# Cross-attention and a mixture of experts on one core: the last groups' sums taken apart, and the last group's network begun earlier

**Trace summary.** One profiled execution on the slowest core, in us unless ns is written; L12 is line 12 of the kernel. 1 busy time (PEld: TensorE's weight loads), 2 busy tenths in 40 slices (PEclk: granted clock), 3 DMA queues, 4 the chain that ended last, 5 costly groups with the idle time before them and its releaser, 6 DMA issues. The chain is left out here.

```text
span 463.6 us, 10177 instructions
## 1 busy us (share of the span) xinstructions
PE 422.5 (91%) x3116; PEld 378.9 (82%) x3116; DVE 291.3 (63%) x818; ACT 265.5 (57%) x475; POOL 247.5 (53%) x388
## 2 busy tenths in 40 slices
PE   5577999999999999999798799999999999999982
PEld 5465888888888888788576689999999999999862
DVE  2757875676755776556668267567667667667532
ACT  2436565665656656565632367667677677677520
POOL 6876478766777778666762014434434434433510
PEclk9969999999999999999999899999999999999997
DMA  7122221233222432182214503223233223221015
GB/s 244 51 69 83 83 90 50 83 94 106 64 67 80 106 106 60 69 234 77 81 58 138 159 13 95 62 86 87 67 83 91 60 82 91 65 77 35 24 31 158
DMA packets 35963, 40.13 MB, mean 87 GB/s; under 512 B 4038, under 2 KB 29384, under 8 KB 35920
## 3 DMA queue, kind: packets, MB, share of 16 engines
q1 hardware_dynamic: 30144, 26.49, 21.3%
q0 software_dynamic: 5344, 12.63, 7.6%
q10 hardware_dynamic: 432, 0.48, 0.4%
HBM read 24.60 MB, written 15.44 MB: 86 GB/s over the span
## 5 line engine op out<-in xcount | busy, mean ns | idle before, releaser
L521 POOL DMA_INDIRECT y<-row_buf,res x61 | 59.3, 973 | 96.5 <-DVE row_buf L961 86.9
L633 ACT CAST w_t<-w 128x1024 fp32r x82 | 85.3, 1044 | 14.6 <-issue 5.8
L483 POOL DMA_INDIRECT token_rows<-stage,pos x64 | 64.2, 1004 | 25.4 <-issue 23.2
L1240 PE MATMUL bank<-xh,w_t 128*128 128x256 f32 x240 | 72.1, 300 | 1.1 <-DVE sg L942 1.1
L641 ACT ACTIVATE sge<-bank 128x512 f32<-128x512 f32 x71 | 42.4, 598 | 48.9 <-PE bank L1242 46.6
L783 DVE TENSOR_TENSOR sg<-sge,bank 128x512 f32<-128x512 f32 x64 | 43.6, 682 | 41.4 <-ACT sge L569 20.3
L1242 PE MATMUL bank<-xh,w_t 128*128 128x256 f32 x240 | 67.0, 279 | 0.0
L1241 PE MATMUL bank<-xl,w_t 128*128 128x256 f32 x240 | 67.0, 279 | 0.0
L1112 PE MATMUL bank<-parts_s,w 128*128 128x512 f32 x128 | 58.7, 458 | 7.9 <-ACT sge L569 7.4
L569 ACT ACTIVATE sge<-bank 128x512 f32<-128x512 f32 x64 | 38.5, 601 | 45.2 <-PE bank L1114 43.7
L942 DVE TENSOR_TENSOR sg<-sge,bank 128x512 f32<-128x512 f32 x60 | 41.1, 686 | 33.8 <-ACT sge L641 33.7
(11 more groups left out here) (187 smaller groups left out, 858.0 us busy)
## 6 DMA issues: line engine op xcount, KB each, us to landing
res<-token_rows SPq DMA_DIRECT2D x30, 257.0 KB, 2.9
res<-x SPq DMA_DIRECT2D x16, 256.0 KB, 4.2
raw<-L_ffn_W SPq DMA_DIRECT2D x16, 256.0 KB, 3.9
cxT<-ctx_t SPq DMA_DIRECT2D x16, 154.0 KB, 3.2
res<-token_rows SPq DMA_DIRECT2D x11, 128.5 KB
token_rows<-padding SPq DMA_DIRECT2D x10, 128.5 KB, 3.0
token_rows<-stage,pos POOLq DMA_INDIRECT x64, 2.8
y<-row_buf,res POOLq DMA_INDIRECT x61, 2.7
```

The source lines that it names most:

```text
L483: nc.gpsimd.indirect_dma_start(rows, bass.IndirectOffsetOnAxis(ap=pos[g % 4][:, j:j + 1], axis=0), stage[g % STAGES][:, j * ROW:(j + 1) * ...
L521: nc.gpsimd.indirect_dma_start(out_rows, bass.IndirectOffsetOnAxis(ap=row_in[t.slot][:, j, 2 * D:ROW].bitcast(I32), axis=0), row_out[t.slo ...
L633: nc.scalar.copy(w12_t[t.slot % 2][:, w * 2 * F:(w + 1) * 2 * F], w12[:, bass.ds(e * (4 * F) + w * 2 * F, 2 * F)].bitcast(F32)).then_inc(T ...
L1240: mm(dst, hi, xh[q][:, :], start=True, stop=False)
```

**Timings so far.**

| what | value |
|---|---|
| time, median of 3 runs | 467.23 us (467.19 to 468.31) |
| profiled execution | 465.41 us, its span 463.6 us |
| mean granted TensorE clock | 0.976 |
| TensorE matmul busy | 422.5 us (91%) |
| DVE, ACT, GpSimd busy | 291.3, 265.5, 247.5 us |
| DMA, mean over the span | 87 GB/s |

**Computes.**

```python
def geglu(x, w1, w2, w3):
    return jax.nn.gelu(x @ w1, approximate=False) * (x @ w2) @ w3

x = x + xattn(ctx, ctx, layernorm(x), Wk, Wq, Wv, Wo, bq, bv, bo)
xf = layernorm(x).reshape(-1, C)
shared = geglu(xf, w1s, w2s, w3s)
idx = argmax(xf @ Wg, axis=-1)
final = sum over e of where((idx == e)[:, None], geglu(xf, W1[e], W2[e], W3[e]), 0.0)
x = x + (shared + final).reshape(B, T, C)
```

**Patch.** The sums of groups 12 to 15 come back in three ways. Groups 12 and 13 (512 KB) are added into `y` by one DMA that GpSimd issues with `accum_op=add`, straight from `res`. Group 14 is read into `y_near`, added by GpSimd and stored from ACT's queue. Group 15 is read into `y_last`, added by DVE, and stored in two halves. All three start when the last scatters have landed, and the reads no longer wait for each other. FFN 15 alternates between two pairs of banks, (2, 3) and (0, 4), and its first step is put into the last tile: TensorE's `up(60)` stands between that tile's transposes and its `r_down`, DVE's `inner(60)` between `s_turned` and `r_out`, and the transposes of the last tile no longer wait for `r_out` of the tile before.

```diff
@@ tiles and banks
-        y_part = spent[:, 0:LATE * G * D]
+        y_near, y_last = spent[:, 0:G * D], spent[:, G * D:2 * G * D]
+        def shared_banks(n):
+            at = UP_BANKS[0] if n >= NK * (NG - 1) and n % 2 else UP_BANKS[1]
+            return bank[at[0]], bank[at[1]]
@@ sync (after the waits for the last scatters)
-            sp.dma_start(y_part[:, cut:].rearrange("p (b d) -> p b d", d=D), out_v[:, last, :]).then_inc(T.y_read, 16)
-            sp.wait_ge(T.y_read, 16)
-            sp.dma_start(y_part[:, 0:cut].rearrange("p (b d) -> p b d", d=D), out_v[:, first, :]).then_inc(T.y_read, 16)
-            sp.wait_ge(T.y_based, 2)
-            sp.dma_start(out_v[:, first, :], y_part[:, 0:cut].rearrange("p (b d) -> p b d", d=D)
-                         ).then_inc(T.y_stored, 16)
+            sp.dma_start(b4(y_last), out_v[:, group(NG - 1), :]).then_inc(T.y_read_last, 16)
+            sp.dma_start(b4(y_near), out_v[:, group(NG - 2), :]).then_inc(T.y_read_near, 16)
...
             store(0, 2)
-            store(3, 1)
-            sp.wait_ge(T.y_stored, 4 * 16)
+            store(2, 2)
+            sp.wait_ge(T.y_stored, 3 * 16)
+            sp.wait_ge(T.y_added, 16)
@@ gpsimd
             run_routed(pool, slot)
 
+            for r in range(RING):
+                pool.wait_ge(scattered[r], landed(r, TILES // RING) + (16 if r == (TILES - 1) % RING else 0))
+            pool.wait_ge(T.acc_ready, NG - 1)
+            late = slice((NG - LATE) * G, (NG - 2) * G)
+            nc.gpsimd.dma_start(out_v[:, late, :], res[:, late, :], accum_op=ALU.add).then_inc(T.y_added, 16)
+            pool.wait_ge(T.y_read_near, 16)
+            nc.gpsimd.tensor_tensor(b4(y_near), b4(y_near), res[:, group(NG - 2), :], ALU.add).then_inc(T.near_based, 1)
@@ scalar
-                nc.scalar.activation(sge[n % 2][:, :], bank[2][:, :], ACT.Gelu).then_inc(T.gelu_done, 1)
+                nc.scalar.activation(sge[n % 2][:, :], shared_banks(n)[0][:, :], ACT.Gelu).then_inc(T.gelu_done, 1)
...
-            act.wait_ge(T.r_inner, 2 * TILES)
+            act.wait_ge(T.r_inner, 2 * TILES - 1)
             for k in range(NK):
                 gelu(NK * (NG - 1) + k)
-            act.wait_ge(T.last_out, 3)
-            at = ((LATE - 1) * G + 2) * D
-            act.dma_start(out_v[:, (NG - 1) * G + 2, :], y_part[:, at:at + D]).then_inc(T.y_stored, 16)
+            act.wait_ge(T.near_based, 1)
+            act.dma_start(out_v[:, group(NG - 2), :], b4(y_near)).then_inc(T.y_stored, 16)
@@ vector (slot of a tile, then the end; inner reads shared_banks(n)[1])
+                if s == TILES - 1:
+                    inner(NK * end, slot=0)
                 if t_has(s, 0) and is_single(t):
                     r_out(t, 0)
...
-            for k in range(NK):
+            for k in range(1, NK):
                 inner(NK * end + k, slot=0)
-            dve.wait_ge(T.y_read, 16)
-            nc.vector.tensor_tensor(y_part[:, cut:], y_part[:, cut:], flat[:, cut:], ALU.add).then_inc(T.y_based, 1)
-            dve.wait_ge(T.y_read, 32)
-            nc.vector.tensor_tensor(y_part[:, 0:cut], y_part[:, 0:cut], flat[:, 0:cut], ALU.add).then_inc(T.y_based, 1)
-            dve.wait_ge(T.y_based, 2)
+            dve.wait_ge(T.y_read_last, 16)
+            nc.vector.tensor_tensor(b4(y_last), b4(y_last), res[:, group(NG - 1), :], ALU.add).then_inc(T.last_based, 1)
+            dve.wait_ge(T.last_based, 1)
             for j in range(G):
                 dve.wait_ge(T.last_down, j + 1)
-                nc.vector.tensor_tensor(y_part[:, at:at + D], y_part[:, at:at + D], bank[LAST_BANKS[j]][:, 0:D],
-                                        ALU.add).then_inc(T.last_out, 1)
+                nc.vector.tensor_tensor(y_last[:, at], y_last[:, at], bank[LAST_BANKS[j]][:, 0:D], ALU.add
+                                        ).then_inc(T.last_out, 1)
@@ tensor
                     if n >= 1:
-                        pe.wait_ge((T.gelu_done, T.inner_ready)[w], n)
+                        pe.wait_ge((T.gelu_done, T.inner_ready)[w], n - 1 if n > NK * (NG - 1) else n)
...
-                    dst = bank[2 + w][:, :]
+                    dst = shared_banks(n)[w][:, :]
...
             def s_turn(t):
                 pe.wait_ge(T.r_inner, 2 * t.n + 1)
-                pe.wait_ge(T.r_out, 2 * t.n)
+                if not (isinstance(t.n, int) and t.n == TILES - 1):
+                    pe.wait_ge(T.r_out, 2 * t.n)
...
                         elif half:
+                            if s == TILES - 1:
+                                up(NK * end)
                             r_down(t, 0)
...
-            for k in range(NK):
+            for k in range(1, NK):
                 up(NK * end + k)
```

More of the change, by code:

```diff
@@ L229, in xattn_moe @@
         xT_ps x_hi x_ready s_turn_ps w12_copied w3_copied r_up_ps r_gelu r_inner r_down_ps r_out
-        y_read y_based last_down last_out y_stored
+        y_read_last y_read_near last_based near_based y_added last_down last_out y_stored
         act_passed dve_passed pool_passed""".split()
@@ L366, in _ @@
                 sp.wait_ge(scattered[r], landed(r, TILES // RING) + (16 if r == (TILES - 1) % RING else 0))
-            cut = (LATE - 1) * G * D
-            first, last = slice((NG - LATE) * G, (NG - 1) * G), slice((NG - 1) * G, NG * G)
-            sp.dma_start(y_part[:, cut:].rearrange("p (b d) -> p b d", d=D), out_v[:, last, :]).then_inc(T.y_read, 16)
-            sp.wait_ge(T.y_read, 16)
-            sp.dma_start(y_part[:, 0:cut].rearrange("p (b d) -> p b d", d=D), out_v[:, first, :]).then_inc(T.y_read, 16)
-            sp.wait_ge(T.y_based, 2)
-            sp.dma_start(out_v[:, first, :], y_part[:, 0:cut].rearrange("p (b d) -> p b d", d=D)
-                         ).then_inc(T.y_stored, 16)
+            sp.dma_start(b4(y_last), out_v[:, group(NG - 1), :]).then_inc(T.y_read_last, 16)
+            sp.dma_start(b4(y_near), out_v[:, group(NG - 2), :]).then_inc(T.y_read_near, 16)
             def store(j, n):
-                at = cut + j * D
                 sp.wait_ge(T.last_out, j + n)
                 sp.dma_start(out_v[:, (NG - 1) * G + j:(NG - 1) * G + j + n, :],
-                             y_part[:, at:at + n * D].rearrange("p (b d) -> p b d", d=D)).then_inc(T.y_stored, 16)
+                             b4(y_last)[:, j:j + n, :]).then_inc(T.y_stored, 16)
             store(0, 2)
-            store(3, 1)
-            sp.wait_ge(T.y_stored, 4 * 16)
+            store(2, 2)
+            sp.wait_ge(T.y_stored, 3 * 16)
+            sp.wait_ge(T.y_added, 16)
         @block.gpsimd
@@ L782, in inner @@
                 into = sg[s % 2 if slot is None else slot]
-                nc.vector.tensor_tensor(into[:, k * 512:(k + 1) * 512], sge[n % 2][:, :], bank[3][:, :], ALU.mult
+                nc.vector.tensor_tensor(into[:, k * 512:(k + 1) * 512], sge[n % 2][:, :], shared_banks(n)[1][:, :], ALU.mult
                                         ).then_inc(T.inner_ready, 1)
@@ L996, in _ @@
             run_routed(dve, slot)
-            for k in range(NK):
+            for k in range(1, NK):
                 inner(NK * end + k, slot=0)
-            late = (NG - LATE) * G
-            flat = res[:, late:NG * G, :].rearrange("p b d -> p (b d)")
-            cut = (LATE - 1) * G * D
-            dve.wait_ge(T.y_read, 16)
-            nc.vector.tensor_tensor(y_part[:, cut:], y_part[:, cut:], flat[:, cut:], ALU.add).then_inc(T.y_based, 1)
-            dve.wait_ge(T.y_read, 32)
-            nc.vector.tensor_tensor(y_part[:, 0:cut], y_part[:, 0:cut], flat[:, 0:cut], ALU.add).then_inc(T.y_based, 1)
-            dve.wait_ge(T.y_based, 2)
+            dve.wait_ge(T.y_read_last, 16)
+            nc.vector.tensor_tensor(b4(y_last), b4(y_last), res[:, group(NG - 1), :], ALU.add).then_inc(T.last_based, 1)
+            dve.wait_ge(T.last_based, 1)
             for j in range(G):
                 dve.wait_ge(T.last_down, j + 1)
-                at = cut + j * D
-                nc.vector.tensor_tensor(y_part[:, at:at + D], y_part[:, at:at + D], bank[LAST_BANKS[j]][:, 0:D],
-                                        ALU.add).then_inc(T.last_out, 1)
+                at = slice(j * D, (j + 1) * D)
+                nc.vector.tensor_tensor(y_last[:, at], y_last[:, at], bank[LAST_BANKS[j]][:, 0:D], ALU.add
+                                        ).then_inc(T.last_out, 1)
         @block.tensor
```

**Estimate beforehand.** After the last tile a chain of transfers, not TensorE, was taken to set the time; about 463.6 - 458.4 = 5.2 us go, less some 0.3 us for competing transfers: 467.2 - 4.9 = 462.3 us, range 460.5 to 465.5.

**After the run.** The edit saved 0.52% of the run time.

The changed kernel takes 465.02 us, the median of 14 runs (462.7 to 469.19), against 467.47 us for the kernel before, also of 14 runs; the ratio is 0.9948, with a 95% interval of 0.9926 to 0.997. It is faster by 2.4 us, half of the 4.9 us forecast.

The account below looks back on a forecast made before the run.

Parts of the forecast that it names:

- the chain of reads, wide add and stores: After the last tile: reads of 2.79 and 5.23 us, DVE's wide add 1.77 us, then short adds and 4.5 us stores set the time.
- the last group's network: FFN 15 at the end: loses a step to the last tile, estimated 2 us, so its products end at 453.0.
- the reads, started together: After the last scatter: both reads (512 KB) estimated at 4.0 us, landing by about 452.4.
- The add on GpSimd: At the tail: GpSimd's add should take 1.28 us, like its subtraction of the same shape.
- the last short add: At the tail on DVE: its adds were to end at 453.9, before the stores at 458.4.
- the step put into the last tile: In the last tile: partly fills TensorE's 0.79 us wait and should hardly move the last scatter.
- the tail from the last scatter's landing to the end: From the landing at 448.33 us: the end was to move from about 463.6 to 458.4, 5.2 us less.
- the unknown: At the tail: the accumulating transfer must read, add and write 512 KB, and no row has one.
- the feared 7.8: GpSimd's issue of the accumulating transfer: 7.8 us if its 1,024 rows went in proportion to 128 rows in 0.97 us.
- the step from the stores to the end: At the program's end: stores at 458.4 in place of about 463.6, so 5.2 us go.
- the way over GpSimd: At the tail: GpSimd's add of 1.28 us, then its store of 4.5 us, an end near 458.2.
- the upper end: Range limit 465.5 us: accumulating issue lasts until 456.1, group 14's add and store behind it end at 461.9.

**Why the prediction was right on the data's path and wrong on the time.**

The forecast was 462.3 us, 4.9 us less than before; the kernel takes 465.02, 2.4 us less than before. The prediction followed the data and left out the end of GpSimd's own program. Point by point:

- That the chain of reads, wide add and stores set the end before, and not TensorE, was right. With the second part undone (the last group's network back in one bank pair, behind the last tile) the kernel took 464.06 us, 0.9944 of the kernel before, against 0.9948 with both parts. So the new way of the sums accounts for the gain, as far as these times can tell.
- That the reads, started together, would land some 4.1 us after the last scatter: the later one took 4.4 us. The add on GpSimd was put at 1.28 us and took 1.26.
- That the last group's network would give its products about 2 us sooner: it was 3 us, 3.7 us after the last scatter in place of 6.7 (6.7 also without the second part), and the last short add ended 5.2 us after the scatter, where 5.6 were forecast.
- That the step put into the last tile would hardly move the last scatter: from the issue of the scatter before it until the last one had landed it took 5.54 us before (442.79 to 448.33) and 5.45 after (445.38 to 450.83).
- That the tail from the last scatter's landing to the end would shrink from 15.3 to 10.1 us: by the stores alone it would have shrunk to about 9.3, since the last one landed 8.9 us after the scatter (459.7 - 450.83), and 0.4 us lay between that landing and the end of the span before. This 9.3 is an estimate: no run took GpSimd out of the tail.
- That the accumulating transfer was the unknown: it did not end last. Its issue took GpSimd 1.69 us, not the feared 7.8, and it landed 7.0 us after the issue began, 1.5 us before the last store.
- The step that failed is the one from the stores to the end: "the stores at 458.4. ... Thus about 463.6 - 458.4 = 5.2 us go". It lets the program end with the stores, and the way over GpSimd with the store behind GpSimd's add (458.2); what GpSimd itself does after its add is put at nothing. In these traces the program ends when every engine has passed its closing instructions (with the changed kernel the others' last ones stand at 464.0, behind GpSimd's at 463.9), and GpSimd closes with a DRAIN that ended 7.2 to 7.3 us after its last instruction.
- That 465.02 us still lies within the stated 460.5 to 465.5 is luck: the upper end was worked out for an accumulating transfer whose issue takes 7.8 us, and that did not come.

The main cause of the measured outcome is this DRAIN. Before the change GpSimd's last instruction ended at 447.2 us and the DRAIN at 454.4, 9.2 us before the end, at no cost. The change gave GpSimd an add that waits for a read and ends at 456.5 us; the DRAIN ends at 463.8 and the span at 464.0, while all stores had landed by 459.7. The tail adds up: 4.4 us until the read has landed, 1.3 us of adding, 7.3 us of DRAIN, 0.2 us to the end, together 13.2 us. Of the 6.0 us that the new way of the data saves (15.3 - 9.3), 3.9 us are given back.

Two runs show it from both sides. With that one add moved to DVE, and nothing else, the kernel took 462.62 us (0.9883 of the kernel before), 2.4 us less than with it on GpSimd, and the tail was 11.1 us in place of 13.2, though GpSimd still ended the program, behind its accumulating transfer. And in the kernel before, one clear of 0.1 us on GpSimd, placed late, made the tail 2.5 us longer (472.18 us in all), with a DRAIN that ended 7.2 us behind the clear and 2.5 us behind the last store.

The Trainium skill tells of DRAIN on the page "VectorE: DVE Perf Modes", section "The DRAIN you can't avoid": the boilerplate ones, of the preamble and postamble around a program, are there said to be constant at about 12 ns, on all five engines. Whether those at the close of this kernel are of that kind no run shows. SP's has that size, with 13 ns; GpSimd's, with 8.58 us in all, TensorE's, with 2.20 us, and ScalarE's, with 0.15 us, don't, and here the measurement decides.

The row that would have told of it was in the trace before the change: the DRAIN with which GpSimd closes the program (line 91), 8.38 us from 446.0. It stood in no list of costly groups, because it isn't counted as busy, and on the chain that ended last with 0.22 us alone (at 445.99, ahead of the last scatter), because the rest of it was hidden behind the reads and the adds.

**What to carry to other kernels.**

The end of a program is the last engine's end, not the last byte's. Before work at the tail is handed to an engine that has been idle there, look at how long that engine takes to close (the instructions of the line that closes the program, waits included), and add this behind its new last instruction; here GpSimd needed 7.2 us, DVE about 0.1 us (with the add moved to it, its last add ended at 456.2 and its DRAIN at 456.3). Here the last add was better on DVE, which closes fast, although GpSimd was free.

**What the runs showed of the hardware.**

- GpSimd's closing DRAIN ended 7.2 or 7.3 us after its last instruction in four kernels, whether that was a scatter's issue, an add of 1.26 or 1.79 us, or a clear of 0.1 us, and, with the clear, with GpSimd's last transfer landed 10 us earlier. Its first DRAIN, at the start of the changed program, took 0.18 us. What GpSimd does in the 7 us at the end no row shows.
- In the two kernels with group 14's add on DVE, where GpSimd ends with the issue of the accumulating transfer (in one of them with a short clear behind it), the DRAIN ended 8.9 and 9.1 us after the last instruction and 3.7 us after the transfer had landed.
- The accumulating transfer of 512 KB took 7.0 us from issue to landing in the changed kernel, and 6.9 to 8.8 us in the four kernels that have it. The queues' table of the changed kernel from 450.8 to 460 us (queue, packets, MB, share of 16 engines' time) shows it as queue 0:

```profile
...
GB/s 0 0 0 71 29 98 31 180 318 327 312 347 347 245 102 100 89 105 156 185 183 189 180 183 180 185 183 196 254 296 323 343 352 332 269 138 82 0 0 0
...
q0 software_dynamic: 1040, 0.52, 51.1%
q1 hardware_dynamic: 1600, 0.79, 29.2%
q10 hardware_dynamic: 528, 0.26, 9.5%
...
```

Each column of the GB/s row is 0.23 us. The transfer had moved only 0.01 MB by 454.0 us, while the reads had moved 0.50 MB, at up to 347 GB/s. Between 455.4 and 456.9 us it alone moved data, at 180 to 189 GB/s. The share adds up the times of packets, which overlap (in that stretch it is 146%): over the whole table the 0.52 MB of the accumulating transfer come to 51%, the 1.05 MB of reads and stores on the two other queues to 39%.
